# Tables of DVE in PSUM, two banks for the products of counts, and no pacing of POOL's scatters in the first stage of a four-layer graph kernel

## The chip, the cores and the metric

One core of a Trainium2 chip. The metric is the device time of the whole kernel in microseconds, median of the runs. The inputs lie in HBM at the start and the output is written to HBM.

## The reference

Four graph layers over 12,500 nodes with 48 features and 400,000 edges, sorted by `dst`. Each layer takes a layer norm and a relu, gathers rows over the edges, sums them by node and adds the result to x.

```
edge_index = stack([src, dst])
h = maximum(layernorm(x), 0);  x = x + segment_sum(edge_weight * h[dst], src) @ W + b
h = maximum(layernorm(x), 0);  x = x + (1 + eps) * h + segment_sum(relu(h[src] + edge_attr_48), dst)
h = maximum(layernorm(x), 0);  x = x + L2(src, dst, h)   # two rounds, self loops, 1/sqrt(deg) on both sides
h = maximum(layernorm(x), 0);  x = x + L3(h)             # one such round, the other way
```

## The kernel before

The kernel has three stages. The first, on which the change bears, sorts the edges by source block and sums the first layer; the second does the second layer, and the third multiplies a dense matrix of edge counts, built in the first, for the last two.

**Units of the first stage.** Edges come in NK = 53 chunks K of 3 slots s, and a slot has SB = 20 columns of 128 edges. The sorted records of a chunk lie in HBM (`recB`) in NB = 98 columns, one for each block of 128 source nodes; they come back in JG = 10 groups g of up to GB = 10 blocks ("buckets"). A counter c = K*10 + g runs over the buckets.

**One slot.** DVE makes a one-hot of the source blocks (`ohA`, L1711) for a slot two ahead and `hsm` (L1719), running counts times a mask, for the next. PE counts (`cwin`, L2177, 20 matmuls) and ranks (`rank`, L2198 and L2200, four times two matmuls), and DVE takes the highest value of each edge (`val`, L1735, four times) and makes the positions (`qpos`, L1757, semaphore e_pos). PE picks the rows of the destination nodes (`pick`, L2189, twice 30 matmuls), with weights `dT` that ACT makes (L2555, L2559), and DVE weighs them into the record (`rec`, L1740). When e_pos has come POOL writes the records: 20 indirect DMAs (`scatter`, L1425), each of 128 records of 396 bytes at places that it reads from `qpos` in SBUF.

**One bucket.** When all scatters of a chunk have landed, SP loads its buckets (`brec`, L2841) and the first row of counts carried over (`car`). ACT copies the codes (`smd`, L2566). DVE makes two one-hots by comparing `smd` with a table of numbers (`soh` 1,280 and `doh` 2,560 elements, `one_hots`, L1727), takes residues (`rm` L1780, `rl` L1793) and adds the sums of the bucket two before (`qa` L1766, `cmx` L1767). PE does 30 matmuls of sums (L2215 to L2219) in banks 4 and 5 and, in five pieces e, 20 products of one-hots (L2233) and up to 5 matmuls of the carry (L2237), each piece into one of three banks (2, 6, 7). ACT casts each piece to fp8 (`stg`, L2588, semaphore e_cv) and stores the bucket's counts (L2593). PE's pieces count up e_ca.

**Order.** All order is written out by hand, slot by slot, in `slot` of each engine. PE does: rank 1, pick 1, one bucket, rank 2, count of the next slot, rank 3, two buckets, rank 0 and pick 0 of the next slot, and a fourth bucket in one slot of three. DVE's order is alike. The chunk of the buckets lags the chunk of the scatters by one or two. ACT also fills the next records' places with empty ones (`prefill`, L1380, 2.4 MB a chunk). After the last chunk come ten groups ("tail") without scatters, in which POOL makes rm and rl (L1445, L1448) and adds the sums to x (L1438).

**Tables.** `ioc` (256 numbers, bf16) and `msk` (3 x 20 pairs, bf16) are in SBUF. The second stage uses a copy of the numbers in PSUM bank 3, `ioB`, made by the copy at L1897.

**Pacing.** From chunk 2 on `scatter` holds POOL ahead of single columns c: `paced` until PE has done a piece of a bucket of this slot (e_ca), `ranked` until PE has done a rank of the next slot (e_rk). For example, with s = 0, column 2 waits for the 4th piece counted from the start of the slot's second bucket, column 4 for the 6th.

Of the kernel before, what the change touches and what calls it, by code (L numbers as in the profile page):

```python
# [14 lines left out]
NB = 98  # L15
# [12 lines left out]
SB = 20  # L28
# [64 lines left out]
def build(nc, x, src, dst, ea, ew, weight, bias, eps, out):  # L93
    with ExitStack() as ctx:
# [135 lines left out]
        def hold(eng, sem_, val):  # L230

            if isinstance(val, int):
                eng.wait_ge(sem_, val)
            else:
                eng.wait_ge(sem_, val).then_inc(s_hold, 1)
# [917 lines left out]
        B8 = pG + [pR] + pTf  # L1153


        ioB = B8[3][:, :].bitcast(BF16)[:, 0:256]
        qpB = B8[3][:, :].bitcast(BF16)[:, 256:258]

# [125 lines left out]

        def product_bank(c, e):

            return B8[(2, 6, 7)[(c * 5 + e) % 3]]

        def settled(r, J):

# [24 lines left out]
        def mcnt(K, s):  # L1315
            return K * 3 + (s - 2)
# [67 lines left out]
        @block.gpsimd  # L1384
        def _(p):
            def io(ins):
                ins.then_inc(q_po, 1)

            io(p.iota(qiof[:, :], [[1, 128]], base=0, channel_multiplier=0, allow_small_or_imprecise_dtypes=True))
            io(p.iota(qp[:, :], [[0, 1]], base=0, channel_multiplier=1, allow_small_or_imprecise_dtypes=True))  # L1390
            io(p.iota(ioc[:, :], [[1, 256]], base=0, channel_multiplier=0, allow_small_or_imprecise_dtypes=True))
            io(p.iota(mio[:, :, :, :], [[SB, 3], [1, SB], [0, 2]], base=0, channel_multiplier=0,
                      allow_small_or_imprecise_dtypes=True))

            PACE = {0: {2: 4, 4: 6, 6: 8, 8: 10, 12: 12, 14: 14, 16: 15, 18: 16},
                    1: {2: 4, 4: 7, 6: 9, 8: 10, 10: 13, 12: 14, 14: 15, 18: 18},
                    2: {2: 8, 4: 10, 6: 13, 8: 14, 10: 15, 16: 16, 18: 19}}
            RANKED = {0: {13: 2, 17: 3}, 1: {9: 1, 13: 3, 17: 4}, 2: {11: 1, 14: 2}}

            def paced(K, s, c):  # L1400

                back, g = SUMMED[s][1]
                hold(p, e_ca, ((K - back) * JG + g) * 5 + PACE[s][c])

            def ranked(K, s, c):

                hold(p, e_rk, (mcnt(K, s) + 1) * 4 + RANKED[s][c])

            def scatter(K, s, first=False, pace=False, following=True):
                n = mcnt(K, s)  # L1410
                hold(p, e_pos, n + 1)
                hold(p, e_mu, n * 2 + 2)
                hold(p, e_me, n + 1)
                hold(p, l_ea[s], landed(K, s))
                if first:
                    p.wait_ge(q_ld[2], 64)
                if s == 0:
                    for h in range(2):
                        hold(p, s_pz[h], K * 16)
                for c in range(15 if first else 0, SB):  # L1420
                    if pace and c in PACE[s]:
                        paced(K, s, c)
                    if pace and following and c in RANKED[s]:
                        ranked(K, s, c)
                    p.indirect_dma_start(recF, bass.IndirectOffsetOnAxis(ap=qpos[:, s, c:c + 1], axis=0),  # L1425
                                         rec[:, s, c, :], None).then_inc(s_sc[s], 16)

            scatter(0, 2, True)
            for s in range(3):
                scatter(1, s)  # L1430
            for K in range(2, NK):
                for s in range(3):
                    scatter(K, s, pace=True, following=(K, s) != (NK - 1, 2))
            def aggregated(g):

                p.wait_ge(e_ad, ((NK - 1) * JG + g) * 2 + 2)
                at = slice(g * GB, g * GB + nbk(g))
                p.tensor_tensor(qx3[:, at, :], qx3[:, at, :], qa3[:, at, 0:D], ALU.add).then_inc(q_po, 1)  # L1438

            p.wait_ge(e_pl, (NK - 1) * JG)  # L1440
            for g in range(JG):
                c, o, r = (NK - 1) * JG + g, g % 2, g % 5
                p.wait_ge(l_b[r], (NK - 1) * 64 + (g // 5 * 32 + 32))
                p.wait_ge(e_ca, c * 5 - 5)
                p.tensor_tensor(rm[:, o, :, :], brec[:, r, :, D:2 * D], brec_u[:, r, :, D:2 * D, 1],  # L1445
                                ALU.subtract).then_inc(e_r1, 1)
                p.wait_ge(e_r1, c + 1)
                p.tensor_tensor(rl[:, o, :, :], rm[:, o, :, :], rm_u[:, o, :, :, 1], ALU.subtract).then_inc(e_pl, 1)  # L1448
                if g == 0:
                    p.wait_ge(e_qn, qn["bias"])  # L1450
                if g >= 2:
                    aggregated(g - 2)
            aggregated(JG - 2)
            aggregated(JG - 1)
            lo, hi = HALF[1]
            p.wait_ge(e_qn, qn["sum11"])
            p.wait_ge(q_po, 4 + JG)
            p.tensor_tensor(qh3[:, lo:hi, :], qx3[:, lo:hi, :], bc(qst[:, 1, lo:hi], D), ALU.subtract).then_inc(q_po, 1)
            lo, hi = HALF[0]
            p.wait_ge(e_qn, qn["res10"])  # L1460
            p.tensor_tensor(xp[:, lo:hi, 2, :], scr[:, lo:hi, :], scr_u[:, lo:hi, :], ALU.subtract).then_inc(q_po, 1)
            p.wait_ge(e_q, qm["flag"])
            fl2 = p.value_load(flag2[0:1, 0:1], min_val=0, max_val=1)
            with p.If(fl2):
                p.wait_ge(e_qn, qn["x1"])
                general_gpsimd(p)
            with p.Else():
                def step(K, g, known):

                    c = K * JG + g  # L1470
                    o = g % 2
                    p.wait_ge(m_re, c + 1)
                    p.tensor_tensor(mpl[:, o, 1, :, :], mpl[:, o, 0, :, :], mpl_u[:, o, 0, :, :, 1],  # L1473
                                    ALU.subtract).then_inc(m_r1, 1)
                    p.wait_ge(m_r1, c + 1)
                    p.tensor_tensor(mpl[:, o, 2, :, :], mpl[:, o, 1, :, :], mpl_u[:, o, 1, :, :, 1],  # L1476
                                    ALU.subtract).then_inc(m_pl, 1)

                steps(p, step)
                p.wait_ge(y_rd, 2 * JG * 6)  # L1480
                p.memset(xi[0][2][64:128, :, 256:320], 0.0).then_inc(z_ms, 1)  # L1481
                p.memset(xi[1][2][64:128, :, 256:320], 0.0).then_inc(z_ms, 1)
                p.memset(xq[64:128, FIRST[2] + 16 // UB:100 // UB, :, :], 0.0).then_inc(z_ms, 1)
# [3 lines left out]
        def _(v):  # L1487
# [135 lines left out]
            for r in (11, 12, 13):  # L1623
# [14 lines left out]
            ch.put(v.tensor_copy(blk2[:, :, 1], blkb))  # L1638
            turned(0)
            v.wait_ge(t_cp, copied(11))  # L1640
            ch.put(v.tensor_tensor(pcs[:, 0:3 * NK].rearrange("p (k s) -> p k s", s=3),
                                   bsB[:, 0:3 * NK].rearrange("p (k s) -> p k s", s=3), bc(kb, 3), ALU.subtract))
            ch.put(v.memset(pcs[:, 3 * NK:160], 0.0))
# [65 lines left out]
            def make_oha(K, s):  # L1709

                v.tensor_tensor(oha_[:, s, :, :].rearrange("p t (c two) -> p t c two", two=2),  # L1711
                                blk2[:, bass.ds(ncol(K, s), SB), :].unsqueeze(2).to_broadcast([128, SB, NB // 2, 2]),
                                ioc[:, 0:NB].rearrange("p (c two) -> p c two", two=2).unsqueeze(1)
                                .to_broadcast([128, SB, NB // 2, 2]), ALU.is_equal).then_inc(e_oha, 1)

            def make_hsm(K, s):

                v.wait_ge(e_hs, mcnt(K, s) + 1)
                v.tensor_tensor(hsm[0:CT, :, :].rearrange("p t (c two) -> p t c two", two=2),  # L1719
                                hs[0:CT, :].rearrange("p (c two) -> p c two", two=2).unsqueeze(1)  # L1720
                                .to_broadcast([CT, SB, NB // 2, 2]),
                                msk[0:CT, s, :, :].unsqueeze(2).to_broadcast([CT, SB, NB // 2, 2]),
                                ALU.mult).then_inc(e_hm, 1)

            def one_hots(out, code, n, w, numbers):
# [44 lines left out]
            def columns(K, g, last=False):  # L1770
# [2 lines left out]
                o, r = g % 2, g % 5  # L1773
                v.wait_ge(e_sm, c + 1)
                reached(v, e_ca, c * 5 - 5)
                one_hots(soh[:, o, :, :], smd[:, r, :, 0, :], GB, 128, ioc)
                v.wait_ge(l_b[r], K * 64 + (g // 5 * 32 + 32))
                if last:
                    return
# [3 lines left out]
            def windows(K, g, last=False):  # L1783

                c = K * JG + g
                o, r = g % 2, g % 5
                one_hots(doh[:, o, :, :], smd[:, r, :, 1, :], GB, 256, ioc)
                if not isinstance(K, int) or c >= 2:
                    add(K - (g < 2), (g - 2) % JG)
                if last:  # L1790
# [304 lines left out]
        def _(t):  # L2095
# [111 lines left out]
            def bucket(K, g):  # L2207
# [16 lines left out]
                for e in range(5):  # L2224
                    for b in range(2 * e, min(2 * e + 2, nbk(g))):
                        ins = sums(b)
                        if b == nbk(g) - 1:
                            ins.then_inc(e_ag, 1)
                    reached(t, e_cv, c * 5 + (e - 2))
                    bank = product_bank(c, e)  # L2230
                    for h in range(2):
                        for b in range(2):
# [779 lines left out]
```

## Time and profile before

| what | value |
|---|---|
| median of 3 runs | 8,489.18 us (8,478.76 to 8,489.93) |
| profiled execution | span 8,670.3 us; no other time is given for it |
| first stage | to about 5,520 us; scatters from 78.5 to 5,457 us |
| second stage | about 5,550 to 6,480 us |
| third stage | to the end |
| mean granted clock of TensorE | 0.80, in the first stage about 0.70 |

The profiled execution has a span 181 us longer than the median of the runs. In the page's slices a digit is the busy share in tenths; in a group of instructions the numbers are busy us, mean ns of one, and the idle time before them with what ended it. "remote" is a release whose origin the profile doesn't show, "issue" time in which the engine waited for nothing that the profile shows. The start of a matmul is when it was issued to the array; its end is modelled.

### The profile page before, as it was taken

What the parts mean: (1) busy time and instruction counts of PE and PEld (TensorE: products, weight loads), DVE (VectorE), ACT (ScalarE), POOL (GpSimd) and SP (SyncE); (2) the same over time, 40 slices, a digit from 0 to 9 for tenths busy, and PEclk for the clock granted to TensorE, in tenths of its full rate; (3) what the DMA queues carried; (4) which work ended last, traced back from release to release, by engine and by line L of the source; (5) the groups of instructions that cost most, each with busy time, mean ns of one, the idle gap of its engine ahead of it and who ended that gap; (6) DMA issues with size and microseconds to landing.
All of it is one profiled execution on the core that took longest, in us unless ns stands there. A gap on an engine that the chain in (4) does not pass through costs nothing.

```text
span 8670.3 us, 239228 instructions
## 1 busy us (share of the span) xinstructions
PE 6342.1 (73%) x98024; PEld 5410.4 (62%) x98025; DVE 5145.1 (59%) x7428; ACT 3592.5 (41%) x6626; POOL 4920.3 (57%) x4228
## 2 busy tenths in 40 slices
PE   5666656656655666666656665699999899999999
PEld 4444444444444444444444444588888899999999
DVE  5655555656655555555555565899999610112665
ACT  3544444444544444444444444588888400000000
POOL 2677777777777777777777776688888300000000
PEclk5766767776766677667766677799999999999999
DMA  6766666666666666666666666599999988888998
GB/s 169 213 199 200 198 194 191 205 197 199 203 198 191 189 190 201 198 190 207 196 188 199 188 206 190 183 318 318 316 315 317 292 267 263 282 279 282 277 266 212
DMA packets 1540125, 1968.87 MB, mean 227 GB/s; under 512 B 620045, under 2 KB 1204095, under 8 KB 1538767
## 3 DMA queue, kind: packets, MB, share of 16 engines
q1 hardware_dynamic: 1064800, 1272.38, 49.3%
q10 hardware_dynamic: 374342, 523.47, 19.2%
q0 software_dynamic: 100000, 158.60, 5.8%
q8 instruction: 777, 12.73, 0.6%
q14 instruction: 206, 1.69, 0.1%
HBM read 1335.36 MB, written 618.65 MB: 225 GB/s over the span
## 4 chain that ended last, share of the span: by engine, by line
PE 43%; issue 18%; DVE 17%; another core or an unknown queue 11%; ACT 6%; DMA 1%; POOL 1%; ACTq 1%; SPq 1%; DVEq 0%; POOLq 0%
PE pG L2350 9%; PE pG L2377 7%; PE pT L2233 5%; DVE doh L1727 5%; ACT stg L2588 3%; PE pT L2350 3%; PE pG L2189 2%; PE pG L2233 2%; PE pR L2350 2%; DVE msum L1939 2%; DVE val L1735 2%; PE pG L2200 2%; PE pT L2237 2%; DVE rm L1780 2%
## 5 line engine op out<-in xcount | busy, mean ns | idle before, releaser
L1425 POOL DMA_INDIRECT recB<-rec,qpos x3125 | 3823.7, 1224 | 1631.3 <-issue 835.3
L2233 PE MATMUL pT<-soh,doh 128*128 128x128 bf16 x7064 | 1192.5, 266 | 515.7 <-issue 309.9
L2588 ACT CAST stg<-pT 128x512 fp8e4<-128x512 f32 x1766 | 1000.3, 589 | 1200.7 <-remote 583.3
L2233 PEld LDWEIGHTS pT<-soh,doh 128*128 128x128 bf16 x7064 | 688.8, 117 | 688.3 <-issue 386.5
L1735 DVE TENSOR_REDUCE val<-pG 128x5 f32<-128x490 f32 x628 | 416.0, 662 | 1011.5 <-remote 461.1
L1727 DVE TENSOR_TENSOR doh<-dm,pG 128x2560 bf16<-128x2560 bf16 x530 | 795.1, 1500 | 1.2 <-ACT dm L2674 1.1
L1727 DVE TENSOR_TENSOR doh<-smd,ioc 128x2560 bf16<-128x2560 bf16 x530 | 792.3, 1495 | 0.0
L2314 PE MATMUL pG<-mpl,doh 128*128 128x144 bf16 x10388 | 763.5, 226 | 33.4 <-POOL mpl L1476 24.8
L2233 PE MATMUL pG<-soh,doh 128*128 128x128 bf16 x3536 | 598.9, 266 | 250.5 <-issue 166.3
L2588 ACT CAST stg<-pG 128x512 fp8e4<-128x512 f32 x884 | 521.4, 590 | 599.4 <-remote 292.3
L2314 PEld LDWEIGHTS pG<-mpl,doh 128*128 128x128 bf16 x10388 | 665.8, 96 | 62.5 <-POOL mpl L1476 50.0
L1481 POOL MEMSET xi<- 64x512 bf16 x1 | 0.5, 519 | 1220.6 <-PE pT L2350 1220.6
L1727 DVE TENSOR_TENSOR soh<-smd,ioc 128x1280 bf16<-128x1280 bf16 x530 | 436.9, 824 | 410.4 <-issue 122.5
L1740 DVE TENSOR_TENSOR rec<-pG,wN 128x480 f32<-128x480 f32 x314 | 205.2, 654 | 738.4 <-remote 665.5
L2237 PE MATMUL pT<-car,qidb 128*128 128x256 fp8e4 x1731 | 609.6, 352 | 39.1 <-issue 39.0
L1473 POOL TENSOR_TENSOR mpl<-mpl 128x480 f32<-128x480 f32 x530 | 523.6, 988 | 199.6 <-ACT mpl L2699 198.7
L2198 PE MATMUL pG<-ohA,qlt 128*128 128x490 bf16 x628 | 304.4, 485 | 451.9 <-DVE val L1735 293.5
L2377 PE MATMUL pG<-xq,yt 128*128 128x144 bf16 x9800 | 615.4, 226 | 12.4 <-DMA xq<-hS 9.9
L2377 PEld LDWEIGHTS pG<-xq,yt 128*128 128x128 fp8e4 x9800 | 614.7, 98 | 12.9 <-issue 10.0
L2013 DVE TENSOR_REDUCE ysC<-pG 128x144 f32<-128x432 f32 (+1 forms) x50 | 24.6, 541 | 937.2 <-PE pG L2350 484.4
L2215 PE MATMUL pR<-brec,soh 128*128 128x49 bf16 x2544 | 418.0, 207 | 207.5 <-issue 96.4
L2302 PE MATMUL pG<-xp,sT 128*128 128x48 bf16 x15582 | 483.5, 183 | 105.1 <-ACT sT L2689 57.2
(268 smaller groups left out, 15861.6 us busy)
## 6 DMA issues: line engine op xcount, KB each, us to landing
recB<-zt ACTq DMA_DIRECT2D x102, 2425.5 KB
brec<-recB SPq DMA_DIRECT2D x477, 495.0 KB
erec<-recB SPq DMA_DIRECT2D x477, 495.0 KB, 5.4
cl<-cA SPq DMA_DIRECT2D x80, 2560.0 KB, 10.9
cA<-stg ACTq DMA_DIRECT2D x530, 320.0 KB
cl<-cA SPq DMA_DIRECT2D x40, 2720.0 KB, 11.3
drow<-dlD SPq DMA_DIRECT2D x157, 640.0 KB
srowB<-srD SPq DMA_DIRECT2D x265, 320.0 KB, 5.7
```

Of the source, the lines that this page charges most:

```text
L1425: p.indirect_dma_start(recF, bass.IndirectOffsetOnAxis(ap=qpos[:, s, c:c + 1], axis=0), rec[:, s, c, :], None).then_inc(s_sc[s], 16)
L1473: p.tensor_tensor(mpl[:, o, 1, :, :], mpl[:, o, 0, :, :], mpl_u[:, o, 0, :, :, 1], ALU.subtract).then_inc(m_r1, 1)
L1727: return v.tensor_tensor(out.rearrange("p b (c two) -> p b c two", two=2), code.unsqueeze(2).to_broadcast([128, n, w // 2, 2]), numbers[:, ...
L1735: v.tensor_reduce(val[:, q * 5:q * 5 + 5], B8[1][:, 0:5 * NB].rearrange("p (t c) -> p t c", c=NB), AX.X, ALU.max).then_inc(e_rd, 1)
L2215: t.matmul(B8[4 + o][:, p0:p0 + D + 1], soh[:, o, b, :], brec_u[:, r, b, D:2 * D + 1, 1], start=True, stop=False, skip_group_check=True)
L2233: ins = t.matmul(bank[:, h * 256 + b * 128:h * 256 + b * 128 + 128], doh[:, o, 2 * e + b, h * 128:(h + 1) * 128], soh[:, o, 2 * e + b, :], ...
L2237: t.matmul(bank[:, 0:256], qidb[:, :], carf[:, r, e * 256:(e + 1) * 256], start=False, stop=True, skip_group_check=True)
L2302: ins = t.matmul(B8[o][:, b * D:(b + 1) * D], sT[:, g % 5, b * 128:(b + 1) * 128], xp[:, g * GB + b, k, :], start=(k == 0), stop=(k == 2))
L2314: ins = t.matmul(B8[2 + 2 * par][:, h * 3 * D:(h + 1) * 3 * D], doh5[:, g % 5, b, h * 128:(h + 1) * 128], mpl_u[:, g % 2, :, b, :, 1], sta ...
L2350: ins = t.matmul(B8[4 * o + b // 3][:, b % 3 * 3 * D:(b % 3 + 1) * 3 * D], clf[u % 3][:, k, b * 128:(b + 1) * 128], (xpc, xw)[r][:, k0 + k ...
L2377: ins = t.matmul(B8[o][:, w * 3 * D:(w + 1) * 3 * D], ytf[o][s][:, n, w * 128:(w + 1) * 128, b], xq[:, FIRST[s] + n, b, :], start=(s == 0 ...
L2588: a.copy(stg[:, o, :, e * 256:(e + 1) * 256], product_bank(c, e)[:, :].rearrange("p (h x) -> p h x", h=2), saturate=False).then_inc(e_cv, 1)
```

## The change

The numbers and the mask are copied into PSUM bank 2 in the set-up, and DVE's comparisons and `hsm` read them there in the first stage (`ioS`, `mskS`). Bank 2 thus leaves the products: pieces go to banks 6 and 7 in turn, and PE waits for one cast more before it writes (e - 1 in place of e - 2). The waits `paced` and `ranked` of POOL and their tables are left out.

```diff
+        ioS = B8[2][:, :].bitcast(BF16)[:, 0:256]
+        mskS = B8[2][:, :].bitcast(BF16)[:, 256:256 + 6 * SB].rearrange("p (s t two) -> p s t two", s=3, two=2)
...
-            return B8[(2, 6, 7)[(c * 5 + e) % 3]]
+            return B8[(6, 7)[(c * 5 + e) % 2]]
...
-            PACE = {0: {2: 4, 4: 6, 6: 8, 8: 10, 12: 12, 14: 14, 16: 15, 18: 16},
-                    1: {2: 4, 4: 7, 6: 9, 8: 10, 10: 13, 12: 14, 14: 15, 18: 18},
-                    2: {2: 8, 4: 10, 6: 13, 8: 14, 10: 15, 16: 16, 18: 19}}
-            RANKED = {0: {13: 2, 17: 3}, 1: {9: 1, 13: 3, 17: 4}, 2: {11: 1, 14: 2}}
-
-            def paced(K, s, c):
-
-                back, g = SUMMED[s][1]
-                hold(p, e_ca, ((K - back) * JG + g) * 5 + PACE[s][c])
-
-            def ranked(K, s, c):
-
-                hold(p, e_rk, (mcnt(K, s) + 1) * 4 + RANKED[s][c])
-
-            def scatter(K, s, first=False, pace=False, following=True):
+            def scatter(K, s, first=False):
...
-                    if pace and c in PACE[s]:
-                        paced(K, s, c)
-                    if pace and following and c in RANKED[s]:
-                        ranked(K, s, c)
...
             scatter(0, 2, True)
-            for s in range(3):
-                scatter(1, s)
-            for K in range(2, NK):
+            for K in range(1, NK):
                 for s in range(3):
-                    scatter(K, s, pace=True, following=(K, s) != (NK - 1, 2))
+                    scatter(K, s)
...
+            ch.put(v.tensor_copy(B8[2][:, 0:128], ioc[:, :].bitcast(F32)))
+            ch.put(v.tensor_copy(B8[2][:, 128:128 + 3 * SB], msk[:, :, :, :].rearrange("p s t two -> p (s t two)").bitcast(F32)))
...
-                                ioc[:, 0:NB].rearrange("p (c two) -> p c two", two=2).unsqueeze(1)
+                                ioS[:, 0:NB].rearrange("p (c two) -> p c two", two=2).unsqueeze(1)
...
-                                msk[0:CT, s, :, :].unsqueeze(2).to_broadcast([CT, SB, NB // 2, 2]),
+                                mskS[0:CT, s, :, :].unsqueeze(2).to_broadcast([CT, SB, NB // 2, 2]),
...
-                one_hots(soh[:, o, :, :], smd[:, r, :, 0, :], GB, 128, ioc)
+                one_hots(soh[:, o, :, :], smd[:, r, :, 0, :], GB, 128, ioS)
...
-                one_hots(doh[:, o, :, :], smd[:, r, :, 1, :], GB, 256, ioc)
+                one_hots(doh[:, o, :, :], smd[:, r, :, 1, :], GB, 256, ioS)
...
-                    reached(t, e_cv, c * 5 + (e - 2))
+                    reached(t, e_cv, c * 5 + (e - 1))
```

## Rows read from the trace of the kernel before

**Rows 1.** The page: span and busy shares.
```profile
span 8670.3 us, 239228 instructions
...
PE 6342.1 (73%) x98024; PEld 5410.4 (62%) x98025; DVE 5145.1 (59%) x7428; ACT 3592.5 (41%) x6626; POOL 4920.3 (57%) x4228
```

**Rows 2.** Window: us, busy (count) of PE, PEld, DVE, ACT, POOL, clock, DMA, GB/s.
```profile
700.00:4812.00 4112.00, 2516.14 (x32627) 1866.90 (x32626) 2421.54 (x4006) 1908.72 (x3758) 2978.49 (x2422) 0.70 0.66 196
```

**Rows 3.** POOL's scatters, 700 to 4,812 us; idle until: us, times.
```profile
L1425 POOL DMA_INDIRECT recB<-rec,qpos x2422: 952/958/6054, 701.0 to 4811.9; - x187
...
  issue: 648.4, 2121
  PE pT L2233: 179.9, 122
  remote: 138.4, 88
  PE pG L2233: 89.1, 64
  DVE qpos L1757: 77.5, 24
```

**Rows 4.** Timeline from 3,011.5 us: start, us, instruction.
```profile
3012.00 4.71 POOL L1425 DMA_INDIRECT recB<-rec,qpos  x1 [0.30 <-issue]
3014.26 1.48 DVE L1727 TENSOR_TENSOR doh<-smd,ioc 128x2560 bf16<-128x2560 bf16 x1
3015.46 0.93 PE L2189 MATMUL pG<-hw,dT 128*128 128x48 bf16 x30
3016.88 0.64 DVE L1740 TENSOR_TENSOR rec<-pG,wN 128x480 f32<-128x480 f32 x1
```

**Rows 5.** Timeline from 3,105.5 us.
```profile
3105.59 0.93 PE L2189 MATMUL pG<-hw,dT 128*128 128x48 bf16 x30
...
3113.53 0.66 DVE L1740 TENSOR_TENSOR rec<-pG,wN 128x480 f32<-128x480 f32 x1 [7.18 <-remote]
```

**Rows 6.** Windows of the five longest runs of scatters under 1 us.
```profile
3106.30:3127.40 21.10, 4.46 (x52) 2.42 (x49) 3.25 (x6) 3.26 (x6) 16.22 (x17) 0.60 0.45 129
3704.60:3722.00 17.40, 6.30 (x59) 3.56 (x57) 0.77 (x2) 1.75 (x3) 13.41 (x14) 0.69 0.56 158
2673.90:2691.30 17.40, 6.16 (x60) 3.47 (x57) 0.74 (x2) 1.76 (x3) 13.40 (x14) 0.68 0.41 130
4415.00:4431.20 16.20, 6.33 (x61) 3.80 (x58) 2.35 (x9) 4.83 (x8) 12.46 (x13) 0.69 0.54 147
2780.50:2796.60 16.10, 6.80 (x59) 3.81 (x56) 0.80 (x2) 3.48 (x6) 12.39 (x13) 0.67 0.42 130
```

**Rows 7.** Windows with stretched scatters, and one in the tail.
```profile
3011.00:3017.00 6.00, 5.39 (x87) 4.54 (x85) 6.00 (x9) 3.90 (x9) 5.40 (x2) 0.72 0.94 298
3044.00:3055.00 11.00, 8.77 (x139) 7.10 (x140) 9.68 (x15) 6.11 (x13) 9.48 (x6) 0.72 1.03 292
5470.00:5481.00 11.00, 7.22 (x130) 6.47 (x128) 10.09 (x13) 7.39 (x19) 9.17 (x6) 0.89 0.67 206
```

**Rows 8.** Groups of DVE: one-hots of the second and the first stage.
```profile
L1727 DVE TENSOR_TENSOR doh<-dm,pG 128x2560 bf16<-128x2560 bf16 x530 | 795.1, 1500 | 1.2 <-ACT dm L2674 1.1
L1727 DVE TENSOR_TENSOR doh<-smd,ioc 128x2560 bf16<-128x2560 bf16 x530 | 792.3, 1495 | 0.0
```

**Rows 9.** Timeline of ACT in the tail.
```profile
5481.68 0.58 ACT L2588 CAST stg<-pT 128x512 fp8e4<-128x512 f32 x1 [1.68 <-PE pT L2233]
5482.16 0.59 ACT L2588 CAST stg<-pG 128x512 fp8e4<-128x512 f32 x1
```

**Rows 10.** PE's waits for casts, 700 to 4,812 us: total, times, longest.
```profile
PE pT L2233 <- ACT stg L2588: 150.5, 135, 4.0
...
PE pG L2233 <- ACT stg L2588: 62.0, 65, 4.0
```

**Rows 11.** POOL's rm in the tail: shortest, median, longest ns.
```profile
L1445 POOL TENSOR_TENSOR rm<-brec x10: 979/1315/2234, 5462.3 to 5506.1; 128x480 f32<-128x480 f32 x10
```

## The prediction

> **What bounds the kernel now.** I read the page first. No engine is full over the 8,670 us: PE has 73%, DVE 59%, POOL 57% [rows 1]. The change lies in the first stage alone, two thirds of the span. So the next view was one window of 4,112 us inside it: with POOL busy 72%, PE 61%, DVE 59%, ACT 46% and the DMA engines 66% [rows 2]. The view of POOL's one line says what POOL does there: 2,422 scatters, one each 1.70 us, so 101.9 us for the 60 of a chunk. The median scatter takes 0.958 us but the longest 6.05, and the issue gap is 0.306 us (648.4 us over 2,121 gaps). POOL waited for DVE's positions only 24 times, 77.5 us; for PE's pieces and for "remote" it waited 407 us [rows 3]. POOL is thus on its way for nearly the whole period, which makes it look like the bound. A chunk divides so: 60 x (0.958 + 0.306) = 75.8 us of scatters as such, 60 x (1.230 - 0.958) = 16.3 us by which they are stretched (2,978.5 us busy over 2,422 is 1.230), and the rest, 9.8 us, of waits.
>
> Two pieces of the timeline show what stretches them and what a scatter does to others. At 3011 us one scatter lasts 4.71 us while DVE makes one-hots back to back (the last of them doh at 3014.26), each with both inputs in SBUF; in that time PE does 30 picks and DVE can take their result 1.4 us after the first one started (3015.46 to 3016.88) [rows 4]. At 3105 us the same 30 picks are issued in the same 0.93 us, but scatters of 0.96 us run one behind the other, and DVE gets the result only at 3113.53, 7.9 us after the first one started. DVE has nothing else to do and waits 7.18 us [rows 5]. So scatters that run freely hold up what PE completes. The five longest unbroken runs of free scatters say the same in bulk: 291 matmuls in 88.2 us, 3.3 per us, with DVE busy 9% [rows 6]. Where scatters are stretched, or are over (the last ten groups), it is 356 in 28.0 us, 12.7 per us [rows 7]. The stage therefore has not one bound but a sum: free scatter time, in which PE crawls, plus the time that PE needs besides.
>
> That sum closes for the kernel before. A chunk has 808 matmuls (32,627 in 40.4 chunks [rows 2]). In the 26.1 us outside the free scatters (16.3 stretched, 9.8 waiting) PE does 26.1 x 12.7 = 331, and the other 477 fall into 75.8 us, 6.3 per us.
>
> **The change, part by part.** *Tables in PSUM.* All 26 one-hot instructions of a chunk (10 soh, 10 doh, 3 hsm, 3 ohA) then read one input from SBUF. DVE's own time stays: the second stage builds doh with its table in PSUM at 1,500 ns, the first with both in SBUF at 1,495 [rows 8]. What goes is the stretching, 16.3 us a chunk on POOL. rm and rl keep two SBUF inputs, so a scatter may still be held beside them; PE works then too, and that share would be stretched time as before, so I take nothing for it. And the stretched time was no loss: PE did its 12.7 per us in it. It is only moved.
> The Trainium skill (VectorE: DVE Perf Modes, the perf-mode tier table) says that tensor_tensor with a PSUM operand falls to one element a cycle. By that rule the 530 doh of the stage, 792 us, would take about twice that, up to +790 us; the row of the second stage disagrees (1,500 against 1,495 ns), so it gets no chance and the sum stays as it is.
>
> *Pacing left out.* The 9.8 us of waits go too, and POOL's next wait is for e_pos, DVE's positions of the next slot. These stand behind the whole slot on PE: rank 1, picks, a bucket, rank 2, count, rank 3. So POOL will run its 20 scatters in 25.3 us with nothing between them, PE will crawl, and after that POOL idles while PE and DVE catch up. What the waits cost POOL they gave to PE.
>
> The new period follows from the same sum. Free scatters still take 75.8 us; the rate of PE inside them decides. Upper bound of the loss, the rate of the five long runs: 75.8 x 3.3 = 250 matmuls, 558 remain, 43.9 us at 12.7, period 119.7 us, or +17.8. Lower bound, the average rate of now, 6.3: 101.9 us, no change. The long runs are those in which DVE had run dry, while a new sequence starts with two groups' one-hots, hsm and ohA still to be made; so I go a third of the way down, to 5.3: 402 matmuls, 406 remain, 32.0 us, period 107.8, +5.9 us. Over 51 paced chunks: +301 us (0 to +908).
>
> *Two banks for products.* Piece e now waits for the cast of piece e-2 and not e-3; behind that wait PE has queued the rest of the bucket and the next rank, for which DVE's reduction and in the end the positions wait. In the quiet tail casts start each 0.48 us and take 0.59 [rows 9]. With two banks a bank's round is a cast (0.59) and the five matmuls that write it (0.28, at 7.22 / 130 us each [rows 7]), 0.87 for two pieces, 0.44 each: under the 0.48 of the casts, so the lower bound is nothing, and while PE crawls the cast is hidden by PE itself. PE's waits for casts are 212.5 us in the 4,112 [rows 10]; were they to double over the stage's 5,400 us, +279. I take +30, near the lower bound (0 to +279).
>
> *Tail and set-up.* In the last ten groups POOL makes rm, rl and adds; rm has a median of 1,315 ns and a shortest of 979 [rows 11]. DVE's freed one-hots let such operations run nearer their shortest: 0.34 x 30 = 10 us; I take -10 (-15 to 0). The two copies into the bank in the set-up have 128 and 60 elements, less than any one-hot's 1.5 us each: nothing.
>
> **Sum.** 301 + 30 - 10 = +321 us on the profiled span of 8,670.3. The median of the runs is 8,489.2, 0.979 of that; scaled, +314 us: 8,803, called **8,800 us**.
>
> **Rivals.**
> *A. POOL is the bound after all* (ends on the other side). Then what holds PE at 3105 us is not the scatters, and without stretching and pacing a chunk needs 75.8 us plus the 10 or so for dependencies: -16 us, times 51, about -800 us scaled, 7,690. For it: POOL's small wait for positions, and the 66% of the DMA engines leave room (67 us). Against it: 1.4 against 7.9 us for the same 30 picks. The Trainium skill (SBUF — State Buffer, who interferes with whom) has it that PE and ACT never wait on anyone; by it the picks could not slow down, and this case would hold. The trace disagrees with 7.9 us. Chance 0.08.
> *B. PE crawls, but less once it always has work* (faster). Some of the 6.3 per us are stretches where PE had nothing to do. At 7.5 per us inside scatters: 568 matmuls, 240 remain, 18.9 us, period 94.7, -7.2 us, -360 scaled, 8,130. It decides from 6.3 up. Chance 0.16.
> *C. Moved only*: 6.3 stays, banks and tail cancel, 8,490. Chance 0.06; this is also the case in which the tables do not free POOL, as rm and rl would hold it.
> *D. The full crawl*: PE inside scatters at 3.3 and DVE, busy 9% there, must do the most of its 60 us a chunk (59% of 101.9) in the rest. +908 plus banks, 9,400. Chance 0.12.
> *E. The banks are what costs*, +279 with the period kept, 8,760. Chance 0.08.
> *The forecast*, own range 8,600 to 9,050: 0.50.
>
> **Numbers.** Slower cases D, E and the forecast 0.70; C 0.06; A and B 0.24. A difference of 0.2% (17 us) is about what a measurement can tell. The range runs from 8,270, six tenths of the way from now to B, to 9,200, two thirds of the way from the forecast to D; some 0.1 lies on each side.
>
> **What would show it.** Right: no scatter over 1.1 us but beside rm or rl, median 0.958; POOL's busy time per scatter down from 1.230 to about 0.96 us; its idle time gone from PE's pieces to DVE's qpos, over 20 us a chunk; doh and soh unchanged in length; a slot that alternates between 25 us of scatters with DVE nearly idle, and a dense phase without. "remote" waits of DVE and ACT grow. PE's waits for stg grow a little. Wrong: a period under 100 us with PE at over 6.3 matmuls per us beside free scatters, or picks that end in 1.4 us there. The number fails mainly if the rate inside scatters is not 5.3: each 0.5 is 3.0 us a chunk, 150 us in all.

## The result and the profile after

The changed kernel takes 7,411.5 us (median of 4 runs, 7,402.6 to 7,417.1) against 8,489.6 (8,478.8 to 8,494.5) of the kernel before on the same chip: a ratio of 0.8728, 95% interval 0.8716 to 0.8741. That is 1,078 us faster, where 314 slower was forecast, and outside the range. The likeliest case had the wrong sign; of the rivals, A ("POOL is the bound after all", 7,690 us, chance 0.08) came nearest.

The page, span and busy shares and the group of the scatters (busy us, mean ns | idle before). Lines after the diff are 16 lower: the scatter's L1425 is L1409.

```profile
span 7413.8 us, 239230 instructions
...
PE 5849.8 (79%) x98024; PEld 5171.5 (70%) x98025; DVE 5096.5 (69%) x7430; ACT 3618.0 (49%) x6626; POOL 4182.5 (56%) x4228
...
L1409 POOL DMA_INDIRECT recB<-rec,qpos x3125 | 3100.0, 992 | 1105.9 <-issue 945.0
...
L1711 DVE TENSOR_TENSOR soh<-smd,pG 128x1280 bf16<-128x1280 bf16 x530 | 429.0, 809 | 576.1 <-ACT smd L2550 538.5
...
L1711 DVE TENSOR_TENSOR doh<-smd,pG 128x2560 bf16<-128x2560 bf16 x530 | 781.4, 1474 | 0.0
```

The span equals the timed runs here. In the profile of before it was 8,670.3 [rows 1], 181 us above them. doh costs 1,474 ns with its table in PSUM (1,495 before [rows 8]): the move cost DVE nothing.

POOL's scatters from 700 to 3,500 us, with shortest, median and longest in ns; the rows behind give POOL's idle time ahead of them by what ended it (us, times), as in [rows 3].

```profile
L1409 POOL DMA_INDIRECT recB<-rec,qpos x2162: 954/958/1896, 699.3 to 3499.0; - x197
...
  issue: 654.4, 2146
  DMA recB<-zt: 4.9, 16
```

Windows: the same stretch, and the longest run of scatters under 1 us (58 in a row); columns as in [rows 2].

```profile
700.00:3500.00 2800.00, 1896.71 (x29146) 1494.36 (x29144) 2131.29 (x3567) 1717.76 (x3353) 2140.95 (x2162) 0.80 0.87 257
2380.40:2453.20 72.80, 48.56 (x786) 38.25 (x784) 54.43 (x93) 45.27 (x88) 55.42 (x58) 0.84 0.87 265
```

Read together: a scatter takes 2,140.95 / 2,162 = 0.990 us and 0.305 of issue follows (654.4 / 2,146). 60 x 1.295 = 77.7 us a chunk, and POOL waits for nothing else; not once for qpos. Its longest scatter is 1.9 us where it was 6.05 [rows 3]. In the long run of free scatters PE starts 786 matmuls in 72.8 us, 10.8 per us, and DVE is busy 75% of it. Before it was 3.3 per us and 9% [rows 6]. POOL is the bound and the other engines keep up with it.

PE's longest waits in that stretch (total, times, longest), as in [rows 10]:

```profile
PE pT L2217 <- ACT stg L2572: 586.7, 227, 10.0
```

They have nearly three times the 212.5 us of before in two thirds of the time, and POOL waits for none of it: its own row above has no wait for PE.

The timeline around one group of picks under free scatters; compare [rows 5].

```profile
2390.44 0.96 POOL L1409 DMA_INDIRECT recB<-rec,qpos  x1 [0.30 <-issue]
...
2391.11 0.93 PE L2173 MATMUL pG<-hw,dT 128*128 128x48 bf16 x30
...
2391.70 0.95 POOL L1409 DMA_INDIRECT recB<-rec,qpos  x1 [0.30 <-issue]
...
2392.15 0.64 DVE L1724 TENSOR_TENSOR rec<-pG,wN 128x480 f32<-128x480 f32 x1
```

Scatters of 0.96 us run one behind the other, and DVE takes the 30 picks' result 1.04 us after the first of them started. In the profile of before this was 7.9 us.

### The profile page after: what moved, and what is told of

Read it like the earlier page. It is cut to its first block and busy times, and to the rows that moved or that the text cites. A ratio compares the mean times of both kernels' runs of the same rounds, so it can differ in the third digit from the quotient of the medians.

```text
span 7413.8 us, 239230 instructions
## 1 busy us (share of the span) xinstructions
PE 5849.8 (79%) x98024; PEld 5171.5 (70%) x98025; DVE 5096.5 (69%) x7430; ACT 3618.0 (49%) x6626; POOL 4182.5 (56%) x4228
## 5 line engine op out<-in xcount | busy, mean ns | idle before, releaser
L1409 POOL DMA_INDIRECT recB<-rec,qpos x3125 | 3100.0, 992 | 1105.9 <-issue 945.0
L2217 PE MATMUL pT<-soh,doh 128*128 128x128 bf16 x10600 | 1595.0, 251 | 874.5 <-ACT stg L2572 846.8
L2572 ACT CAST stg<-pT 128x512 fp8e4<-128x512 f32 x2650 | 1464.2, 585 | 552.7 <-PE pT L2217 332.0
L2217 PEld LDWEIGHTS pT<-soh,doh 128*128 128x128 bf16 x10600 | 963.3, 111 | 1041.2 <-ACT stg L2572 911.8
L2221 PE MATMUL pT<-car,qidb 128*128 128x256 fp8e4 x2597 | 841.7, 324 | 0.0
L1711 DVE TENSOR_TENSOR soh<-smd,pG 128x1280 bf16<-128x1280 bf16 x530 | 429.0, 809 | 576.1 <-ACT smd L2550 538.5
L1711 DVE TENSOR_TENSOR doh<-smd,pG 128x2560 bf16<-128x2560 bf16 x530 | 781.4, 1474 | 0.0
L1455 POOL TENSOR_TENSOR mpl<-mpl 128x480 f32<-128x480 f32 x530 | 523.6, 988 | 199.0 <-ACT mpl L2683 198.0
L2286 PEld LDWEIGHTS pG<-xp,sT 128*128 128x128 bf16 x15582 | 443.0, 96 | 152.5 <-ACT sT L2673 105.6
L1458 POOL TENSOR_TENSOR mpl<-mpl 128x480 f32<-128x480 f32 x530 | 523.5, 988 | 41.5
L1988 DVE STREAM_TRANSPOSE yt<-xi 128x2560 f32<-128x2560 f32 x147 | 352.3, 2398 | 246.2 <-PE pG L2361 185.3
```

What stands on the lines that cost most here:

```text
L1711: return v.tensor_tensor(out.rearrange("p b (c two) -> p b c two", two=2), code.unsqueeze(2).to_broadcast([128, n, w // 2, 2]), numbers[:, ...
L2217: ins = t.matmul(bank[:, h * 256 + b * 128:h * 256 + b * 128 + 128], doh[:, o, 2 * e + b, h * 128:(h + 1) * 128], soh[:, o, 2 * e + b, :], ...
L2221: t.matmul(bank[:, 0:256], qidb[:, :], carf[:, r, e * 256:(e + 1) * 256], start=False, stop=True, skip_group_check=True)
L2286: ins = t.matmul(B8[o][:, b * D:(b + 1) * D], sT[:, g % 5, b * 128:(b + 1) * 128], xp[:, g * GB + b, k, :], start=(k == 0), stop=(k == 2))
L2572: a.copy(stg[:, o, :, e * 256:(e + 1) * 256], product_bank(c, e)[:, :].rearrange("p (h x) -> p h x", h=2), saturate=False).then_inc(e_cv, 1)
```

## The experiments

Was it the tables, the banks or the waits? Four kernels hold the four mixed cases.

**x1, waits left out alone.** Of the kernel before:

```diff
                 for c in range(15 if first else 0, SB):
-                    if pace and c in PACE[s]:
-                        paced(K, s, c)
-                    if pace and following and c in RANKED[s]:
-                        ranked(K, s, c)
                     p.indirect_dma_start(recF, ...
```

> The kernel before with its pacing waits left out and nothing else: tables in SBUF, three product banks. Theory P (POOL is the bound, its chunk is free scatters 75.8 us + stretching 16.3 + waits 9.8): the 9.8 us go, 51 chunks, about -490 us, near 8,000 us, and the stretching stays. Theory L (what PE completes late sets the time, and the waits of POOL on PE are what brings the lateness): the picks end in 1.7 us as in the changed kernel, and most of the gain is here, under 7,700. Theory S (my forecast's sum: free scatters hold PE up, the waits gave it air): not faster, 8,450 to 8,900.

Measured: 8,492.1 us, ratio 1.0001 (0.9991 to 1.0010). Its scatters from 700 to 3,500 us:

```profile
L1421 POOL DMA_INDIRECT recB<-rec,qpos x1707: 954/959/5841, 699.0 to 3499.5; - x190
...
  issue: 519.1, 1703
  DVE qpos L1753: 1.2, 4
```

No wait is left, and a chunk takes 2,800 / 1,707 x 60 = 98.4 us. Theory P missed by 490 us: there were no 9.8 us to be had from the waits. The number is that of S, but POOL is on its way without a break, so PE doesn't hold it up. The span, 8,489.6, now equals the timed runs, and the late picks are gone, as L has it, but without L's gain. No theory fits as it stands, which is the question that x5 answers.

**x2, two banks alone.** Of the kernel before:

```diff
-            return B8[(2, 6, 7)[(c * 5 + e) % 3]]
+            return B8[(6, 7)[(c * 5 + e) % 2]]
...
-                    reached(t, e_cv, c * 5 + (e - 2))
+                    reached(t, e_cv, c * 5 + (e - 1))
```

> The kernel before with its products in two banks (6 and 7, bank 2 unused) and nothing else. Theory P: POOL keeps its 101.9 us a chunk and its waits hold it until PE's pieces are done; at two banks those come later if at all, so 0 to +100 us on 8,489. Theory L3 (the third bank is what makes PE late): the picks end in 1.7 us and the time falls by 300 us or more. The forecast's term for the banks was +30 us (0 to +279).

Measured: 8,438.0 us, 0.9937 (0.9920 to 0.9953): 0.6% faster, where P had 0 to +100 us and L3 300 less, so neither holds. The scatters' row on its page, 61 us less busy than x5's below:

```profile
L1425 POOL DMA_INDIRECT recB<-rec,qpos x3125 | 4118.1, 1318 | 1105.2 <-issue 883.6
```

The 51 us are thus in the scatters' own time, held a little less. Why two banks do that is open.

**x3, tables and banks, waits kept** (the changed kernel with PACE, RANKED and their waits put back).

> The changed kernel with the pacing waits put back: tables in PSUM, two banks, waits. Theory P: stretching gone, waits kept: 75.8 + 9.8 = 85.6 us a chunk against the 77.7 of the changed kernel, 51 x 7.9 = +400 us, near 7,800. The waits may grow, since a faster POOL reaches them sooner: up to 8,200. Theory L with the waits as its cause: picks end late again (5 us and more) and the time is 8,200 to 8,500. Theory T (the tables in SBUF are what makes PE late): the picks end in 1.7 us here although POOL waits.

Measured: 7,401.2 us, 0.8712 (0.8697 to 0.8727). Its scatters on the page:

```profile
L1427 POOL DMA_INDIRECT recB<-rec,qpos x3125 | 3078.9, 985 | 1114.1 <-issue 851.8
```

x2 and x3 differ in the tables alone: 8,438 to 7,401. None of the values offered for P (7,800 to 8,200) holds; of the 9.8 us a chunk of waits that were to stay nothing is seen in the time.

**x4, banks and waits changed, tables in SBUF.** Of the changed kernel:

```diff
-                one_hots(doh[:, o, :, :], smd[:, r, :, 1, :], GB, 256, ioS)
+                one_hots(doh[:, o, :, :], smd[:, r, :, 1, :], GB, 256, ioc)
```

and likewise soh, ohA (ioc) and hsm (msk).

> The changed kernel with DVE reading its tables from SBUF again: two banks, no pacing. Theory P: the stretching is back, 16.3 us a chunk or more: 77.7 + 16.3 = 94 us, 51 x 16.3 = +830 us, near 8,200. Theory T: picks end late (5 us and more), time 8,200 to 8,500. Theory L with the waits as its cause: picks end in 1.7 us and the time is that of P or less. If the forecast's sum holds, no more than +100 us, as stretched time is no loss.

Measured: 8,428.0 us, 0.9929 (0.9910 to 0.9948). That is 228 us above P, which took the stretching from the first profile as 16.3 us a chunk; between x4 and the changed kernel it is 19.3 (2,800 / 1,732 x 60 = 97.0 against 77.7). The tables are worth 1,017 us of the 1,078; two banks and no waits together 61. Against x2, 8,438, the waits are again worth nothing that the intervals can tell. The page:

```profile
L1409 POOL DMA_INDIRECT recB<-rec,qpos x3125 | 4081.7, 1306 | 1107.1 <-issue 950.0
```

**x5, the kernel before, profiled once more.** PE's lateness, on which the forecast rests, was in none of these four profiles.

> The kernel before, unchanged, profiled once more. In the profile on which the forecast rests the span was 8,670 us, 181 over its timed runs, 30 picks took 5 to 8 us under free scatters, and PE's results came late; in the four profiles since, two of them with SBUF tables and one change each, the span equals the timed runs and the picks take 0.94 or 1.4 us. Theory O: the lateness belonged to that one execution; now span near 8,489, picks 0.94 or 1.4 us, POOL's chunk near 98 us with under 2 us of waits for anything, stretching about 20 us. Theory I: it needs the waits and the third bank together; then it is back, with a span over 8,600 and picks over 5 us.

Measured: 8,496.8 us in its one run. The page, and the scatters from 700 to 4,812 us, the stretch of [rows 3]:

```profile
span 8494.6 us, 239228 instructions
...
L1425 POOL DMA_INDIRECT recB<-rec,qpos x3125 | 4179.2, 1337 | 1103.8 <-issue 901.3
```

```profile
L1425 POOL DMA_INDIRECT recB<-rec,qpos x2506: 954/959/5839, 696.7 to 4811.8; - x193
...
  issue: 722.7, 2371
  PE pT L2233: 26.2, 86
  PE pG L2233: 12.8, 42
```

The same program, and the 407 us of waits for PE and "remote" of [rows 3] are 39 us, each some 0.3 us long, as long as an issue gap. A chunk is 98.5 us, not 101.9; 60 x (1.337 - 0.958) = 22.7 us of that is stretching, not 16.3. The span agrees with the timed runs. Theory O holds: the late picks belonged to that one execution, and the 181 us by which it ran behind its timed runs were the sign of it. DVE's waits ahead of `rec`, which takes the picks, from 700 to 3,500 us (total, times, longest), first in the profile of before, then in x5:

```profile
DVE rec L1740 <- remote: 343.9, 77, 19.8
```

```profile
DVE rec L1740 <- DMA recB<-rec,qpos: 145.1, 29, 8.6
...
DVE rec L1740 <- PE pG L2189: 20.6, 43, 0.6
```

In x5 DVE waits for picks 0.6 us at most. Its long waits there are for POOL's scatters, which have to read the slot's `rec` before it may be written again. No wait in this profile, or in any of the other twelve, is put down to "remote". The Trainium skill (NOTIFIC — the notification-queue block, section 7.1) tells of a setting in which a full ring of profile records stalls the engine that produces them; whether that happened here no run shows.

The timeline of the same profile, with one scatter held:

```profile
3081.86 1.16 DVE L1711 TENSOR_TENSOR ohA<-blk,ioc 128x1960 bf16<-128x1960 bf16 x1
...
3082.00 4.70 POOL L1425 DMA_INDIRECT recB<-rec,qpos  x1 [0.30 <-issue]
...
3082.95 0.81 DVE L1727 TENSOR_TENSOR soh<-smd,ioc 128x1280 bf16<-128x1280 bf16 x1
...
3083.69 0.64 DVE L1780 TENSOR_TENSOR rm<-brec 128x480 f32<-128x480 f32 x1
...
3084.26 1.48 DVE L1727 TENSOR_TENSOR doh<-smd,ioc 128x2560 bf16<-128x2560 bf16 x1
3085.66 0.65 DVE L1766 TENSOR_TENSOR qa<-pR,qa 128x490 f32<-128x490 f32 x1
...
3087.00 0.96 POOL L1425 DMA_INDIRECT recB<-rec,qpos  x1 [0.30 <-issue]
```

The scatter starts inside ohA, and soh, rm and doh follow without a gap, all with two SBUF inputs; doh ends at 3,085.74. The scatter ends at 3,086.70, its own 0.96 us later. qa, with an input in PSUM, runs beside it. So this one was held to the end of the unbroken train of such instructions, and then took its usual time. The Trainium skill (SBUF — State Buffer, who interferes with whom) says that tensor_tensor with both inputs in SBUF contends with GpSimd's reads, and that the second to start is blocked until the first is over; the trace agrees, and adds that a hold can go on over four such instructions in a row, 3.74 us (4.70 - 0.96).

It doesn't always. Five microseconds earlier another scatter starts inside soh:

```profile
3076.81 0.82 DVE L1727 TENSOR_TENSOR soh<-smd,ioc 128x1280 bf16<-128x1280 bf16 x1
...
3077.03 1.42 POOL L1425 DMA_INDIRECT recB<-rec,qpos  x1 [0.30 <-PE pT L2233]
...
3077.54 0.65 DVE L1780 TENSOR_TENSOR rm<-brec 128x480 f32<-128x480 f32 x1
...
3078.11 1.48 DVE L1727 TENSOR_TENSOR doh<-smd,ioc 128x2560 bf16<-128x2560 bf16 x1
```

It ends at 3,078.45, so its own 0.96 us began at 3,077.49, where soh gives way to rm, although rm and doh follow without a gap. From 700 to 3,500 us all 57 scatters that are caught in ohA wait until doh is over, as do 24 of 28 caught in hsm. But 41 caught in a soh right behind qpos, and 38 caught in a rm with doh behind it, go on when that one instruction is over. What decides between the two is open.

What follows the hold bears on the rates of PE in [rows 6]. A window over the run of free scatters behind it, and that stretch's longest waits:

```profile
3087.00:3125.80 38.80, 5.31 (x71) 4.18 (x71) 1.73 (x3) 3.69 (x8) 29.65 (x31) 0.56 0.28 81
```

```profile
DVE soh L1727 <- ACT smd L2566: 28.7, 2, 28.5
ACT smd L2566 <- DMA car<-cA: 26.4, 1, 26.4
...
PE pT L2233 <- ACT stg L2588: 23.6, 1, 23.6
...
ACT rec L2546 <- DMA recB<-rec,qpos: 11.4, 1, 11.4
DVE rec L1740 <- DMA recB<-rec,qpos: 8.6, 1, 8.6
```

PE does 71 matmuls in 38.8 us, 1.8 per us, fewer than the 3.3 of [rows 6], in a profile without one late pick. PE isn't slowed, it has nothing to do. First ACT and DVE wait for POOL's scatters to free the slot's rec. Then the whole chain stands: ACT's smd needs the next chunk's brec, and SP issues that load only when the scatters of that chunk are over, here at 3,120.97, with nothing from it in the 25 us before:

```profile
3095.58 0.39 SPq L2832 DMA_DIRECT2D rec<-in_edge_attr_dram  x1
3120.97 0.34 SPq L2841 DMA_DIRECT2D brec<-recB  x1
```

DVE has then nothing to make, so no train holds a scatter: here scatters run free *because* all others wait for POOL.

**x6, x7, x8: one table alone in PSUM** (doh; ohA and hsm; soh), on x4, each by the edit above turned round for that table.

> The kernel without pacing and with two banks, tables in SBUF (8,428 us), with the table of doh alone moved to PSUM. All four tables together give 8,428 to 7,411, 1,017 us. A scatter caught in one of DVE's trains (ohA, hsm, soh, rm, doh, qa, cmx, rl) was held to the train's end. If each instruction holds it for its own time alone, doh gives its share of the excess of scatters that begin in doh, 120 of 613 us: about -200 us, 8,230. If what holds a scatter is the unbroken train, doh with a PSUM operand opens it before its end: -350 to -600 us, 7,830 to 8,080.

> The same with the tables of ohA and hsm alone in PSUM. Scatters begun in these two had 327 of the 613 us excess. If each holds for its own time: their time in a chunk is 3 x (1.16 + 1.19) = 7.1 us, so at most -360 us, 8,070. If the train holds: its first two cars are gone, the scatters wait from soh on: -300 to -500 us, 7,930 to 8,130. The gain of each table alone and of all: additive if own time counts; more than the sum for all together if trains count.

> The same with the table of soh alone in PSUM. soh is 10 x 0.81 = 8.1 us a chunk. Own time: scatters begun in it had 80 of 613 us, -130 us, 8,300. Train: the train breaks between hsm and rm, then rm, doh and what follows still hold: -200 to -350 us, 8,080 to 8,230.

Measured on one chip, where before takes 8,506.6: x6 7,712.6 us, 0.9062 (0.9046 to 0.9077); x7 8,220.0, 0.9657 (0.9641 to 0.9673); x8 8,007.7, 0.9418 (0.9402 to 0.9434). From x4's 0.9929 that is 0.087, 0.027 and 0.051 of the time before: some 735, 230 and 435 us, 1,400 in sum where all together give 1,020. Each one's scatters from 700 to 3,500 us (shortest/median/longest):

```profile
L1409 POOL DMA_INDIRECT recB<-rec,qpos x2017: 954/958/3840, 699.9 to 3499.4; - x184
```

```profile
L1409 POOL DMA_INDIRECT recB<-rec,qpos x1797: 954/959/3627, 699.5 to 3499.2; - x200
```

```profile
L1409 POOL DMA_INDIRECT recB<-rec,qpos x1885: 954/959/2327, 699.5 to 3498.0; - x189
```

Own time would give doh 200 us and soh 130; they gave 735 and 435, more than even the train's ranges. ohA and hsm gave 230: within own time's "at most -360", and under the train's 300 to 500. The train's other forecast, that all tables together give more than the sum of the single ones, failed: they give less. So own time is refuted by doh and soh, and the train has the right sign there, but neither forecasts the sizes.

A break in the train serves scatters caught ahead of it: without soh in it the longest falls from 5.84 to 2.33 us. I had expected ohA and hsm to be worth about as much as doh, since most excess began in them, and they are worth a third. The scatters are caught further on: of x4's excess over 0.958 us (613 us from 700 to 3,500 us) 25 us lay with scatters that start in rm; in x7 it is 193 of 532. Nor is it always the end of the train that frees them: in x6 the train ends with rm, yet 36 of 37 scatters that start in ohA go on when soh is over.

**x9, a quarter of the scatters left out** of the changed kernel: is POOL the bound, and what is next?

```diff
-                for c in range(15 if first else 0, SB):
+                for c in range(15, SB) if first else range(0, 15):
```

(and the counts awaited, 15 x 16 a slot.)

> The changed kernel with the last five scatters of every slot of 20 left out, so that a quarter of the edge rows isn't delivered to the buckets; PE, DVE and ACT do all they did. Theory P (POOL alone sets the chunk): 45 scatters x 1.29 us = 58 us a chunk, 52 chunks x 19.4 = about -1,000 us, near 6,400. But the DMA engines (87% busy in the changed kernel) and DVE (76% of 77.7 = 59 us a chunk) and PE (68%, 53 us at a granted clock of 0.80) stand close behind, so the chunk may stop at 60 to 68 us: 6,450 to 6,900. If instead PE's or DVE's chain of one slot sets the chunk and POOL only fills it, the time stays within 100 us of 7,411.

Measured: 6,937.6 us, 0.8173 (0.8159 to 0.8187), some 475 below the changed kernel. The time fits neither POOL alone (6,400) nor a chain of one slot alone (7,311 and over): it lies between them, and 38 us above the range of 6,450 to 6,900. The scatters from 700 to 3,500 us:

```profile
L1409 POOL DMA_INDIRECT recB<-rec,qpos x1844: 952/958/1749, 699.5 to 3499.5; - x185
...
  issue: 511.4, 1677
  DVE qpos L1741: 493.0, 123
```

A chunk is now 2,800 / 1,844 x 45 = 68.3 us (60 to 68 was expected), and POOL waits 493 us for positions, once a slot: what ends in qpos, over PE and DVE, bounds at 68.3. So it lies 9.4 us a chunk under POOL's 77.7. The DMA engines are 91% busy in this stretch, and whether they take part in that bound isn't separated.

**x10, rm in two halves around doh**, in the changed kernel: an attempt to gain more.

```diff
-                v.tensor_tensor(rm[:, o, :, :], brec[:, r, :, D:2 * D], brec_u[:, r, :, D:2 * D, 1],
-                                ALU.subtract).then_inc(e_r1, 1)
+                v.tensor_tensor(rm[:, o, 0:5, :], brec[:, r, 0:5, D:2 * D], brec_u[:, r, 0:5, D:2 * D, 1],
+                                ALU.subtract)
...
                 one_hots(doh[:, o, :, :], smd[:, r, :, 1, :], GB, 256, ioS)
+                if not last:
+                    v.tensor_tensor(rm[:, o, 5:GB, :], ...).then_inc(e_r1, 1)
```

> The changed kernel with DVE's rm, the first of its two remaining instructions in a group with both inputs in SBUF, made in two halves with doh between them. In the changed kernel scatters that begin in rm take 1.25 us on average against 0.958, and the excess of all is 2.0 us a chunk. If a scatter is held until the end of the instruction in which it begins, halves hold half as long: 0.5 to 0.8 us a chunk less, 52 chunks, -25 to -40 us (0.3 to 0.5%). If it is not held by rm's length but by something else, no change.

Measured: 7,447.6 us, 0.8775 (0.8762 to 0.8788); the changed kernel 0.8728. 0.5% slower, a miss with the wrong sign. Its scatters on the page:

```profile
L1409 POOL DMA_INDIRECT recB<-rec,qpos x3125 | 3126.0, 1000 | 1105.2 <-issue 943.3
```

POOL's row is 26 us longer. From 700 to 3,500 us 242 scatters take over 1.06 us, against 186 in the changed kernel, and are held 0.35 us on average against 0.38: hardly shorter, and more of them. Of the 242, 106 start in rl, where it was 12. Why the edit brings them there is open.

**x11 and x12, the changed kernel and the one with waits, five rounds on one chip.**

> The changed kernel unchanged, beside the next on one chip. The first comparison had 7,411 us for it and 7,401 with the pacing waits put back, on different chips, with intervals that overlap (0.8716 to 0.8741 and 0.8697 to 0.8727). Theory P: POOL is always on its way in both, so the waits cost nothing beyond what they spare in stretching; both within 0.2% of each other.

> The changed kernel with the pacing waits put back, once more, on the same chip as the changed kernel. If the waits cost POOL something, this is 20 us or more behind; if they keep scatters away from rm (excess 1.6 us a chunk against 2.0 in the first two profiles), it is 10 to 20 us ahead; between these, no difference.

Measured: 7,419.4 (0.8717, 0.8705 to 0.8729) and 7,426.6 (0.8723, 0.8710 to 0.8735): no difference. The waits cost nothing with either place of the tables. Nor do they keep scatters away from rm: x12's mean scatter is 0.996 us, x11's 0.994. No version that delivers all rows beats the changed kernel by more than can be measured.

**All runs that deliver all rows, on one line.** If POOL sets the time, the busy and idle time of its scatters on the page must move as the whole does. Against x5 (4,179.2 + 1,103.8 = 5,283.0) and the time of before on each one's chip:

| kernel | busy + idle of the scatters | less than x5 | time less than before |
|---|---|---|---|
| x1, no waits | 5,274.9 | 8 | -3 |
| x2, two banks | 5,223.3 | 60 | 51 |
| x4, both | 5,188.8 | 94 | 61 |
| x7, ohA and hsm | 5,006.8 | 276 | 287 |
| x8, soh | 4,794.2 | 489 | 499 |
| x6, doh | 4,503.1 | 780 | 794 |
| x10, split rm | 4,231.2 | 1,052 | 1,037 |
| x12, waits back | 4,224.6 | 1,058 | 1,085 |
| x11, changed again | 4,211.6 | 1,071 | 1,092 |
| changed | 4,205.9 | 1,077 | 1,078 |
| x3, waits back | 4,193.0 | 1,090 | 1,088 |

No row is off by more than 33 us, and of the changed kernel's 1,077 us all lie in the busy time (4,179.2 to 3,100.0): held scatters. The idle time is the same to 2 us.

## Why the prediction was wrong

**The step that failed** is "So scatters that run freely hold up what PE completes", and with it "The stage therefore has not one bound but a sum". It rested on two readings.
- *The picks of 7.9 us* [rows 5]. x5 doesn't repeat them, nor does any other profile of this study. I scaled the sum by 0.979 to meet the timed runs, when 181 us too many were a reason to doubt the trace wherever it showed unexplained lateness with "remote" as releaser. What made the picks late in that execution stays open.
- *The 3.3 matmuls per us* [rows 6]. The number is right, but it is no effect of the scatters: PE does 10.8 per us beside them when it has work (after). A low rate beside free scatters also comes without any late pick, when all others wait for POOL (x5, 1.8 per us). In the five windows themselves it was the lateness of the first reading once more. The longest waits of PE and DVE in the first of them:

```profile
PE pG L2198 <- issue: 8.4, 1, 8.4
DVE rec L1740 <- remote: 7.2, 1, 7.2
```

In the other four, too, the longest are for "remote", 5.8 to 9.4 us. I chose the windows by what POOL did and read what PE did in them as its effect, without asking for what PE waited.

**"The stretched time was no loss" and "It is only moved"** failed as well. Stretched time was lost time, and nearly the whole gain is its end: x3 against x2, the tables alone, 1,037 us; and the chunk fell from 98.5 to 77.7 us, 20.8 x 52 = some 1,080.

**What the forecast had right**: the structure of POOL's chunk, 75.8 us of free scatters and issue (77.7 with the 2 us that remain); that the tables end the stretching (median 0.958, 0.990 a scatter from 1.337); that doh and soh keep their length (1,474 and 809 ns); and that the scatters still over 1.1 us run beside rm or rl (all 158 from 700 to 3,500 us). The Trainium skill (VectorE: DVE Perf Modes, the perf-mode tier table) would have had doh take twice its time with both inputs in SBUF; the trace disagrees a second time. Of its signs, POOL's idle time did not move to qpos, no phase with DVE nearly idle came, and "a period under 100 us with PE at over 6.3 matmuls per us" came, the sign it named for being wrong.

**The waits**, -9.8 us a chunk in rival A and in the sum: 0 (x1, x11 against x12). 9.8 was that one execution's; in x5 they are issue gaps.

**The banks**, +30 us (0 to +279): -51 with the tables in SBUF (x2), for a reason that is open. PE's waits for casts were not the price, as PE is not the bound. **The tail**, -10: not measured apart; nothing is left over for it in the table's row of the changed kernel.

**Rival A** had the mechanism and 7,690 us. It missed by 280. Its 16 us a chunk are the 16.3 of stretching alone, as the 9.8 us of waits that it took away and "the 10 or so for dependencies" that it put back cancel; there were 22.7 of stretching, and 20.8 went. Both other terms were nil, and for the dependencies x9 shows why, as they fit in 68.3 us. What I held against A was the 7.9 us. The Trainium skill (SBUF — State Buffer, who interferes with whom) has the rule that PE never waits on anyone, which I set aside for one reading of one trace. The trace of the changed kernel agrees with it: 0.93 us of issue and 1.04 to DVE, under free scatters.

## What to carry to other kernels

If a profiled execution is some per cent longer than the timed runs of the same kernel, profile it again before building on anything late or unexplained in it. A correlation by window says nothing on direction: ask the waits who waits for whom, and an engine whose idle time is all issue gap is the first candidate for the bound, however low its busy share on the page, and leaving out a part of its work (x9) tests it. Where GpSimd issues indirect DMAs on the critical path, keep DVE's instructions with two SBUF inputs short and apart: one operand in PSUM took the hold away here at no cost to DVE, and the longest instruction of the train alone, doh, brought 735 of the 1,020 us. Gains of such steps can't be added up.

## What the hardware showed that I had not expected

- A hold can outlast the instruction in which it began: 4.70 us for a scatter of 0.96, over ohA, soh, rm and doh; with soh's table alone in PSUM the longest falls from 5.84 to 2.33 us. Other scatters (41 in soh, 38 in rm, in x5) are let go after one instruction, though the next follows without a gap.
- The gains of single tables, 735, 230 and 435 us, exceed that of all four, 1,020.
- Two of 14 profiles are of the kernel before; in one of these two 30 picks could take 7.9 us to be done, and the execution took 181 us more. Its cause is open.
- With rm and rl the only instructions left with both inputs in SBUF, 60 x (0.990 - 0.958) = 1.9 us a chunk of holding remain, and cutting rm in halves made the kernel 0.5% slower.
